# Low-rank terms applied to the tokens in the first attention, and the quantised weights finished and turned earlier

## The edit

The first attention multiplies its input by the three stacked low-rank matrices a once (48 rows), and adds a product with b to each projection of q, k and v; the term of the output projection is still added into its weights, in two pieces inside attn0. The loads of the tables move to ScalarE's queue, and the loads of the feed-forward's weights ahead of those of the attention. The vacated places in the norms get warming products and 14 steps of the quantisation; attn0 has the other 34, and qff none. norm1 turns the six fills of the gate weights; qff turns those of up before the first block of tokens, and those of down behind its gate and up products.

```diff
-EARLY, LATE = 4, 8
-QUANT = (8, 0, 0, (1, 1, 0, 1), (1, 1, 0, 1), (1, 0, 1, 1), (1, 1, 0, 1), (1, 0, 1, 1), (1, 1, 1, 1), (1, 1, 1, 2), (1, 1, 1, 1))
+QUANT = (5,1,2,(1,1,1,1),(1,1,1,1),(1,1,1,1),(1,1,1,1),(1,1,1,1),(1,1,1,1),(1,1,0,0),(0,0,0,0))
...
+        if beside_act is not None:
+            beside_act(act, 0)
         norm.diagonal(act)
         norm.affine(act)
+        if beside_act is not None:
+            beside_act(act, 1)
...
+        def project_low():
+            for k in range(KD):
+                mm = pe.matmul(acc_ps[0:RANKS, 0, :], a_in[:, k * RANKS:(k + 1) * RANKS], tokens(src, k), start=(k == 0), stop=(k == KD - 1))
+            mm.then_inc(low_full, 1)
+
         def project_qk(g):
             wait(pe, qk_kept, (0, 0, 1, 3)[g])
+            if g == 3:
+                pe.wait_ge(out_merged, 2)
             for s in range(2):
                 for k in range(KD):
                     at = s * L0_INNER + g * P
-                    mm = pe.matmul(qk_home[g][:, s * S:(s + 1) * S], w_in[:, k, at:at + P], tokens(src, k), start=(k == 0), stop=(k == KD - 1))
+                    pe.matmul(qk_home[g][:, s * S:(s + 1) * S], w_in[:, k, at:at + P], tokens(src, k), start=(s == 0 and k == 0), stop=False, skip_group_check=True)
+            if g == 0:
+                pe.wait_ge(low_kept, 1)
+            for s in range(2):
+                mm = pe.matmul(qk_home[g][:, s * S:(s + 1) * S], b_in[:, s * L0_INNER + g * P:s * L0_INNER + (g + 1) * P], low[:, :], start=False, stop=True, skip_group_check=True)
             mm.then_inc(qk_full, 1)
 
         def project_v(t):
             for k in range(KD):
-                mm = pe.matmul(v_home[t], tokens(src, k)[:, t * P:(t + 1) * P], w_in[:, k, 2 * L0_INNER:3 * L0_INNER], start=(k == 0), stop=(k == KD - 1))
-            mm.then_inc(v_full, 1)
+                pe.matmul(v_home[t], tokens(src, k)[:, t * P:(t + 1) * P], w_in[:, k, 2 * L0_INNER:3 * L0_INNER], start=(k == 0), stop=False)
+            pe.matmul(v_home[t], low[:, t * P:(t + 1) * P], b_in[:, 2 * L0_INNER:3 * L0_INNER], start=False, stop=True).then_inc(v_full, 1)
+
+        def out_low(n):
+            pe.wait_ge(qk_kept, 3)
+            wait(pe, out_merged, n)
+            for i in range(2):
+                mm = pe.matmul(proj_ps[:, i * D:(i + 1) * D], a_out[:, (2 * n + i) * P:(2 * n + i + 1) * P], b_out[:, :], start=True, stop=True)
+            mm.then_inc(out_low_full, 1)
...
+        project_low()
...
+            if u < 2:
+                out_low(u)
...
+        act.wait_ge(low_full, 1)
+        act.activation(low[:, :], acc_ps[0:RANKS, 0, :], ACT.Copy, scale=1.0 / RANK).then_inc(low_kept, 1)
...
+        def merge_out(n):
+            dve.wait_ge(out_low_full, n + 1)
+            w = w_out[:, 2 * n:2 * n + 2, :]
+            dve.scalar_tensor_tensor(w, proj_ps[:, :].rearrange("p (k n) -> p k n", n=D), 1.0 / RANK, w, ALU.mult, ALU.add).then_inc(out_merged, 1)
...
+            if u < 2:
+                merge_out(u)
...
-        for d, source in tables:
-            sp.dma_start(d, source).then_inc(loaded, 16)
...
+        keep_warm(pe, warm, full, full[:, :], 6)
         pe.wait_ge(table_kept, 1)
         pe.wait_ge(windowed, 1)
         for m in range(KD):
             mm = pe.matmul(out_ps[:, m, :], table[:, m * P:(m + 1) * P], features[:, :], start=True, stop=True)
         mm.then_inc(fused, 1)
+        keep_warm(pe, warm, full, full[:, :], 3)
...
+        for d, source in tables:
+            act.dma_start(d, source).then_inc(loaded, 16)
...
-class Lora:
...
+    def turn(self, pe, which):
+        for f in which:
+            dst, rows, tiles = self.fills[f]
+            pe.wait_ge(self.weights.quantised, 3 if f < self.n_gate else 6 if f < self.n_up else 8)
+            wait(pe, self.kept, f - 1)
+            for t, tile in enumerate(tiles):
+                w = tile.shape[0]
+                mm = pe.transpose(self.ps[0:rows, f % 2, t * w:(t + 1) * w], tile, self.ident[0:w, 0:w])
+            mm.then_inc(self.turned, 1)
+
+    def keep(self, act, which):
+        for f in which:
+            dst, rows, tiles = self.fills[f]
+            act.wait_ge(self.turned, f + 1)
+            n = sum(t.shape[0] for t in tiles)
+            bank = self.ps[0:rows, f % 2, 0:n]
+            if len(dst.shape) == 3:
+                bank = bank.rearrange("p (t n) -> p t n", n=P)
+            act.activation(dst, bank, ACT.Copy).then_inc(self.kept, 1)
...
         begin(pe, after)
         turn_x(0)
         turn_x(1)
-        pe.wait_ge(weights.quantised, 6)
-        for f in range(n_up):
-            turn_weights(f)
-            keep_warm(pe, gu_ps[:, 3, 0:S], ident, tokens(src, 0), 1)
+        turner.turn(pe, range(turner.n_gate, turner.n_up))
+        keep_warm(pe, gu_ps[:, 3, 0:S], ident, tokens(src, 0), 3)
         turn_xq(0)
         gate_up(0)
-        keep_warm(pe, x_ps[:, 0, 0:S], ident, tokens(src, 0), 5)
-        pe.wait_ge(weights.quantised, 8)
-        for f in range(n_up, len(fills)):
-            turn_weights(f)
         turn_xq(1)
+        turner.turn(pe, range(turner.n_up, len(turner.fills)))
         gate_up(1)
...
-        for f in range(n_up):
-            keep_weights(f)
+        turner.keep(act, range(turner.n_gate, turner.n_up))
         keep_xq(0)
         gate(0)
-        for f in range(n_up, len(fills)):
-            keep_weights(f)
         keep_xq(1)
+        turner.keep(act, range(turner.n_up, len(turner.fills)))
         gate(1)
...
-        weights.steps(dve, LATE)
...
-    prefetch = [(got_consts, const_loads), (got_lora_out, lora_out_loads), (got_lora, lora_loads), (got_quant, [(raw[:, :], dram["w_quant"])]), (got_l1, l1_loads), (got_local, local_loads)]
+    prefetch = [(got_consts, const_loads), (got_quant, [(raw[:, :], dram["w_quant"])]), (got_lora, lora_loads), (got_l1, l1_loads), (got_local, local_loads)]
...
+    warm_ps = start.psum("warm_ps", [P, BANK])
+
+    tok = token_features(nc, started, dram, xn, no_bias, prefetch, warm_ps[:, 0:P], full)
 
     @start.tensor
     def _(pe):
-        lora.products(pe, range(0, 2))
+        pe.wait_ge(zeroed, 1)
+        keep_warm(pe, warm_ps[:, 0:P], full, full[:, :], 14)
 
     tok_norm = layer_norm(nc, "tok_norm", tok.done + loads_ready(got_consts, const_loads), norms, xn, h, gamma=tok_g, beta=tok_b,
-                          beside_pe=lambda pe, i: lora.products(pe, ([2], [3], [])[i]),
-                          beside_dve=lambda dve, i: lora.sums(dve, ([], [0, 1], [], [2])[i]))
+                          beside_dve=lambda dve, i: quantiser.steps(dve, (0, 4, 0, 4)[i]), warming=WARMING)
     norm0 = layer_norm(nc, "norm0", tok_norm.done, norms, h, xn,
-                       beside_pe=lambda pe, i: lora.products(pe, ([4, 5], [6], [7])[i]),
-                       beside_dve=lambda dve, i: (lora.sums(dve, ([3], [4, 5], [6], [7])[i]), quantiser.steps(dve, (EARLY, 0, 0, 0)[i])))
+                       beside_dve=lambda dve, i: quantiser.steps(dve, (2, 4, 0, 0)[i]), warming=WARMING)
     start.free()
-    attn0 = quad_attention(nc, "attn0", norm0.done + lora.done, xn, h, split(l0[:, 0:L0_IN_COLS], KD, None),
-                           split(l0[:, L0_IN_COLS:L0_IN_COLS + L0_OUT_COLS], None, D), ident, causal, L0_HD ** -0.5, quantiser)
-    norm1 = layer_norm(nc, "norm1", attn0.done, norms, h, xn, warming=WARMING)
-    qff = quantised_feed_forward(nc, norm1.done, quantiser, xn, h, raw, quantiser.scaled_raw, ident)
+    attn0 = quad_attention(nc, "attn0", norm0.done + loads_ready(got_lora, lora_loads), xn, h, split(l0[:, 0:L0_IN_COLS], KD, None),
+                           split(l0[:, L0_IN_COLS:L0_IN_COLS + L0_OUT_COLS], None, D), ident, causal, L0_HD ** -0.5, quantiser,
+                           a_in, b_in, a_out, b_out)
+    turner = WeightTurner(nc, quantiser, raw, quantiser.scaled_raw, ident)
+    norm1 = layer_norm(nc, "norm1", attn0.done, norms, h, xn, warming=WARMING,
+                       beside_pe=lambda pe, i: turner.turn(pe, ((0, 1, 2), (3,), (4, 5))[i]),
+                       beside_act=lambda act, i: turner.keep(act, ((0, 1, 2), (3, 4, 5))[i]))
+    qff = quantised_feed_forward(nc, norm1.done, quantiser, turner, xn, h, ident)
...
-        quantiser.unscaling(pool, range(0, 6))
+        quantiser.unscaling(pool, range(0, 8))
...
-        "l0_a_in": np.stack([x[f"L0_attn_a{c}"] for c in "qkv"], 1),
-        "l0_b_in": np.concatenate([spread(x[f"L0_attn_b{c}"].T) for c in "qkv"], 1),
+        "l0_a_in": packed(np.concatenate([x[f"L0_attn_a{c}"] for c in "qkv"]).T),
+        "l0_b_in": np.concatenate([np.pad(spread(x[f"L0_attn_b{c}"].T), ((0, 0), (i * L0_INNER, (2 - i) * L0_INNER))) for i, c in enumerate("qkv")]),

```

More of the change, by code:

```diff
@@ L40 @@
 RANK = 16
+RANKS = 3 * RANK
 FF = 682
@@ L253, in affine, with layer_norm @@
                            scale=self.gamma[:, k:k + 1]).then_inc(self.s.normed, 1)
-def layer_norm(nc, name, after, norms, src, dst, gamma=None, beta=None, beside_pe=None, beside_dve=None, warming=(0, 0, 0), twice=False):
```

(88 more changed lines are left out.)

## The program it belongs to

```python
def lora_linear(x, w, a, b):                       # rank 16
    return x @ w.T + LORA_SCALING * (x @ a.T @ b.T)
def fp4_linear(x, w):                              # blocks of 16, levels 0 .. 6
    return jnp.einsum('bsk,nk->bsn', fp4_quant_dequant(x), fp4_quant_dequant(w))
h = _L0_tok_ref(...)          # embedding, 3-token window features, fusion, norm
h = h + _L0_attn_ref(_layernorm(h))   # 16 heads of 16, causal; q, k, v, out are lora_linear
h = h + _L0_ffn_ref(_layernorm(h))    # silu(gate) * up, down: three fp4_linear, 256 x 704
h = h + _L1_attn_ref(_layernorm(h))   # 16 heads of 64, full
h = h + _L1_ffn_ref(_layernorm(h))    # 6 layers: local attention and gated feed-forward
```

## Where the time went without the edit

| | before |
|---|---|
| time, median of 2 runs (lowest to highest) | 656.58 us (656.19 to 656.97) |
| the profiled execution's own time | 656.77 us |
| its span (cores 648.5 to 655.0) | 655.0 us |
| PE busy | 609.4 us (93%) |
| VectorE, ScalarE, GpSimd busy | 408.0, 322.3, 167.0 us |
| chain that ended last, by engine | PE 76%, DVE 15%, ACT 3%, issue 3% |
| last table of tok on chip | 9.58 us from the span's start |
| TensorE busy, 0 to 150 us | 122.91 us |
| VectorE busy, 0 to 150 us | 89.71 us |

### Profiler output for the unedited kernel

How to read it: one execution, slowest core, us unless ns; L and a number is a source line. 1 busy time by engine, 2 the same in 40 slices (tenths; PEclk the granted TensorE clock), 3 DMA queues, 4 the chain that set the end, 5 groups by cost and what they waited for, 6 DMA issues and landing times.

```text
span 655.0 us, 11974 instructions; the slowest of 8 cores (648.5 to 655.0 us)
## 1 busy us (share of the span) xinstructions
PE 609.4 (93%) x4160; PEld 441.9 (67%) x4160; DVE 408.0 (62%) x1364; ACT 322.3 (49%) x995; POOL 167.0 (25%) x206
## 2 busy tenths in 40 slices
PE   6898878897999799999999999999999999999997
PEld 2454545675566465798578867796679757985787
DVE  3277693851565359844885389636973598448853
ACT  1215442412445327753676267734774377636762
POOL 1022120101000045312640156015611453126400
PEclk9999778989999899999999999999999999999999
DMA  6950000000600005520353014320452055103100
GB/s 184 329 174 1 1 0 2 0 1 0 258 1 1 1 8 171 201 69 7 91 223 124 9 37 170 167 73 14 158 202 74 0 171 201 67 1 115 64 2 18
DMA packets 19498, 55.45 MB, mean 85 GB/s; under 512 B 11575, under 2 KB 16447, under 8 KB 16879
## 3 DMA queue, kind: packets, MB, share of 16 engines
q1 hardware_dynamic: 19439, 54.69, 24.6%
HBM read 51.27 MB, written 0.26 MB: 79 GB/s over the span
## 4 chain that ended last, share of the span: by engine, by line
PE 76%; DVE 15%; issue 3%; ACT 3%; DMA 1%; SPq 1%; POOL 0%; DVEq 0%; POOLq 0%; ACTq 0%
PE lay_score_ps L910 7%; PE lay_pt_ps L844 4%; PE lay_turn_ps L910 4%; PE lay_proj_ps L879 4%; PE lay_acc_ps L879 3%; PE lay_proj_ps L804 3%; PE lay_score_ps L799 3%; DVE lay_probs L1034 3%; PE lay_val_ps L918 2%; PE lay_acc_ps L918 2%; PE lay_score_ps L827 2%; PE lay_val_ps L858 2%; PE lay_turn_ps L814 2%; DVE lay_qk_rot L1075 2%; PE lay_val_ps L866 2%
## 5 line engine op out<-in xcount | busy, mean ns | idle before, releaser
L1152 POOL TENSOR_TENSOR lay_rnorm<-lay_rnorm,expo 128x8 f32<-128x8 f32 x48 | 82.7, 1724 | 3.5
L969 ACT ACTIVATE lay_probs<-lay_probs,lay_neg_max 128x128 f32<-128x128 f32 x192 | 74.5, 392 | 4.4 <-DVE lay_neg_max L1034 4.4
L804 PE MATMUL lay_proj_ps<-att,xr 128*128 128x512 f32 x144 | 69.1, 602 | 0.4 <-DVE xr L245 0.4
L1034 DVE CUSTOM_DVE_ANT_0 lay_probs<-lay_score_ps,local_mask,lay_rnorm 128x128 f32<-128x128 f32 x192 | 57.6, 347 | 12.1 <-PE lay_score_ps L827 11.6
L1147 POOL TENSOR_SCALAR lay_rnorm<-lay_ssq 128x8 f32<-128x8 f32 x48 | 15.6, 324 | 134.8 <-DVE lay_ssq L1063 101.4
L910 PE MATMUL lay_score_ps<-lay_xn,w_ff 128*128 128x128 f32 x384 | 46.8, 275 | 0.0
L978 ACT ACTIVATE lay_probs_t<-lay_pt_ps 128x256 f32<-128x256 f32 (+1 forms) x72 | 32.6, 453 | 27.7 <-PE lay_pt_ps L844 26.9
L910 PEld LDWEIGHTS lay_score_ps<-lay_xn,w_ff 128*128 128x128 f32 x384 | 44.8, 192 | 0.0
L949 ACT ACTIVATE lay_sq<-lay_proj_ps 128x512 f32<-128x512 f32 x36 | 21.3, 591 | 44.3 <-PE lay_proj_ps L804 44.3
L804 PEld LDWEIGHTS lay_proj_ps<-att,xr 128*128 128x128 f32 x144 | 25.0, 190 | 22.3 <-issue 21.1
L230 POOL TENSOR_TENSOR tower_norm_rstd<-tower_norm_var,expo 128x2 f32<-128x2 f32 x5 | 3.5, 699 | 141.2 <-DVE tower_norm_var L225 107.7
(11 more groups left out here) (258 smaller groups left out, 1388.8 us busy)
## 6 DMA issues: line engine op xcount, KB each, us to landing
att<-in_w SPq DMA_DIRECT2D x5, 3072.0 KB, 12.0
w_ff<-in_w_ff SPq DMA_DIRECT2D x6, 2304.0 KB, 9.0
att<-in_w SPq DMA_DIRECT2D x5, 1024.0 KB, 4.8
tower_l<-in_l_w SPq DMA_DIRECT2D x1, 4096.0 KB, 28.5
att<-in_w SPq DMA_DIRECT2D x1, 4096.0 KB, 15.2
lay_v_shift<-lay_v_sb SPq DMA_DIRECT2D x48, 64.0 KB, 2.0
tower_raw<-in_w_quant SPq DMA_DIRECT2D x1, 2240.0 KB, 17.4
tower_spare<-in_l_w SPq DMA_DIRECT2D x1, 2048.0 KB, 9.5
```

Of the source, the lines that this page charges most:

```text
L804: mm = pe.matmul(bank, of_half(k, part, True), w, start=(k == 0), stop=(k == KD - 1))
L969: act.activation(probs[:, p % PROBS, j, t, :], probs[:, p % PROBS, j, t, :], ACT.Exp, bias=neg_max[:, p % PROBS, j, t:t + 1], scale=-1.0, ...
L1034: dve.tensor_tensor_reduce(probs[:, p % PROBS, j, t, :], score_ps[:, j, half(t)], mask[:, t, :], rnorm[:, g % 2, t, head:head + 1], 3e38, ...
L1152: pool.tensor_tensor(rnorm[:, g % 2, t, :], rnorm[:, g % 2, t, :], expo[:, :], ALU.pow).then_inc(rnorm_ready.sem, 1)
```

## Forecast, written ahead of the run

TensorE sets the pace in the first 155 us, except VectorE in the middle of the first attention. Start -13, attention +2, norm1 +1, feed-forward -8.5 sum to -18.5 us; 638.5 us predicted, range 632 to 646.

## Timing with the edit

New time over old: 0.994, so faster.

| | before | changed |
|---|---|---|
| ratio of the times, with 95% interval | 1 | 0.994 (0.9912 to 0.9968) |
| lowest time in all rounds | 656.19 us | 650.71 us |
| undisturbed die of the profiled execution, median of its cores | 651.5 us | 642.9 us |
| same die, fastest and slowest core | 650.3, 655.0 us | 636.1, 650.5 us |

The change makes the kernel 0.6% faster, about 4 us, where 18 us were forecast. In the profiled execution of the changed kernel cores 0 and 1 were held at a lower clock from about 120 to 300 us, a disturbance that the ratio leaves out, so what follows is read from die 1.

A forecast was written before the change was run, and what follows sets the result against it.

The forecast's parts named there:

- The start: Ahead of the first attention: token stage slightly earlier and faster, tok_norm and norm0 7.5 to 8 us each; -13 us.
- The first attention: About 8 us of new TensorE products, mostly hidden in a 5 us wait or under VectorE's 34 steps; +2 us.
- norm1: The norm behind the first attention takes six fills, partly waiting for ScalarE's copies; +1 us.
- The quantised feed-forward: Second gate and up product starts about 13 us behind stage's start instead of 21.7, half the fills; -8.5 us.
- The rival that was named: Start at lower level, throttle into attention; start gains some 5 us, feed-forward 5; 647 us, within 2% (chance 0.20).

## Review

### Why the prediction was wrong

It forecast 638.5 us, 18 us less than before, and the kernel gained 4 us (ratio 0.994, 0.9912 to 0.9968). The main cause: the start did not become 13 us shorter on the cores that set the time, because the tables of the token stage now share the DMA engines with the 2,240 KB of quantised weights, come late, and find TensorE at the lower of its two levels (1.87 us instead of 1.02 for the same product). Of the 14 us by which the slowest cores miss the forecast, 11 to 12 are the start's. With the six table loads put back ahead of the weights, and nothing else changed, the kernel took 647.1 us beside 653.0 for the changed kernel and 656.9 for the one before: ratios of 0.983 and 0.995. That is 5.9 us of the loss. The rest of the start stayed lost there, because on two of eight cores the token stage ran mostly at the lower level (12.0 and 11.6 us instead of 7.2) though their tables were in use by 9.0 us; the slowest began the attention at 38.6 us.

- **The start, forecast at -13 us: the step that failed.** It assumed a slightly earlier token stage at the upper level on every core, and two norms of 7.5 to 8 us each instead of 24 together. The norms nearly did that: on the slowest core of each of two traces of the changed kernel they took 17.0 and 17.8 us, 7.3 and 6.5 less than before. What failed was the stage ahead of them. The tables came 3.4 and 1.8 us later than before, and the stage behind them took 2.7 us more (12.8 instead of 10.1), so of the start only 1.2 and 2.0 us were gained. TensorE idled for 5.7 and 6.4 us between the opening warming and the tables, and that stage then ran at a granted clock of 0.50, which is the 1.2 GHz level; 4.4 us of it are warming products. Over all cores the tables were in use anywhere from 8.3 to 15.7 us (8.3 to 10.6 before), and the attention started anywhere from 32.2 to 44.7. Where they came by 8.8 us and the level held, the stage took 7.2 us and the attention started at 32.2 and 32.3 us: the mechanism was right, and the condition for it was missed.
- **That both parts count was shown apart.** With 32 opening warming products in place of 14 the tables were in use from 9.9 to 14.5 us, but the stage behind them took 7.2 us on seven cores of eight; what that is worth in time was not measured on an ordinary chip. With the tables early and no warming at all the kernel took 650.6 us, 3.6 us more than with it. With early tables and 22 opening products every core started the attention at 31 to 33 us, as forecast. That kernel, too, was timed only on a chip where the stages behind the change were slow on some cores, so that the forecast time would have come with it is not shown.
- **The loads.** On a late core of the changed kernel, from 3 to 13 us, the queue with the tables moved 0.54 MB in 18.8% of the engines' time, and the other queue, with the weights, 1.82 MB in 67.7%. The Trainium skill, "DMA: Bandwidth & Descriptors", section "Issuing engines are not separate DMA queues", says that transfers started by different engines interleave on the same 16 DMA engines, and that issuing from several saves only the issue time. The traces agree: both queues moved data in the same 10 us, the last table issue ended near 3.5 us instead of near 5.3, and the tables came up to 5 us later all the same. Whether the second queue or the place of the weights ahead costs more was not tried alone.
- **The level.** The same product took 1.02 us behind 1.15 us of idling and 1.86 us behind 6.4 us. The Trainium skill, "TensorE: Matmul & The Clock Gate", section "HAM oscillation — how this bites in real kernels", describes waits for DMA that send the array back to half rate; by this rule a late table costs twice, and the traces of the late cores agree. A late table is not the only way there: a core with its tables in use at 8.9 us, behind 1.9 us of idling, ran the first product in 1.02 us and the next at the lower level. Why stays open.
- **The first attention, forecast at +2 us: right in direction, mis-sized.** It was +3.7 and +4.6 us on the slowest cores (57.9 to 61.6, and 57.4 to 62.0). The new products were thought to hide in a wait of 5 us for the first division and under VectorE's rounding steps. That wait was 2.35 us on both slowest cores, and VectorE did not set the end of the stage: it had 44.1 us of work in 62.0, TensorE 53.8, and VectorE waited 7.3 us for the last product, 3.5 before. With the low-rank products left out the stage took 52.8 to 53.1 us on seven cores of eight, instead of 59.5 to 61.8: 6.5 to 9 us of the products' 10.5 to 12 us of busy time show, where 2 were forecast. Without them the stage is some 5 us shorter than before the change, so it grew by only some 4: among what else changed, its first eight products ran at the upper level (2.00 us, 3.75 before), and VectorE's own work fell by 0.7 us.
- **norm1, forecast at +1:** +1.5 on both slowest cores. The variance products wait for a fill that waits for ScalarE's copy.
- **The quantised feed-forward, forecast at -8.5:** -9.2 to -9.3 on every undisturbed core (44.6 to 35.4). The mechanism was right: the second set of gate and up products started 14.2 us behind the stage's start on the slowest core of the first trace, 13 forecast and 21.7 before. That gives 7.5 us. The other 1.8 us were luck: those sixteen products took 4.9 us instead of 6.7, at a granted clock of 1.00 instead of 0.75, which the forecast did not count and whose cause stays open. The term is more than the whole gain.
- **The rival that was named**, a start at the lower level plus a throttle that follows the denser work into the attention, at 647 us, had its first half right. The second half is not borne out: on the slowest cores the granted clock in the attention was 0.86 and 0.83, 0.85 before, and with all warming ahead of the attention left out the attention took 60.5 to 63.7 us, no less than the 59.5 to 62.1 with it. That rival still left 5 us of the start and 5 of the feed-forward, and the range ended at 646: both took a typical core's start for the slowest one's.

### What to carry to other kernels

On eight cores a change at the start is worth what it gives the core whose loads come last: read the landing times of all cores, not of one. Small loads that the first products wait for belong ahead of large ones, and a burst that lifts TensorE's level must last until they land. Ahead of moving work under another engine's, compare the busy times of both in that stage: where TensorE already had 46 of 58 us and VectorE 45, most of what TensorE got showed.

### What the runs showed of the hardware that was not expected

- The same loads in the same program were in use from 8.3 to 15.7 us on the eight cores of one execution when two queues were filled at once, and from 7.5 to 9.0 us with one queue and the small loads first.
- Idle time alone did not decide TensorE's level: one core kept the upper level across 3.27 us of idling behind a warming of 9.4 us, another lost it in the second product behind only 1.89 us of idling and a warming of 6.0 us.
- With the tables first another load comes to the front. On a core with early tables, whose tok_norm starts at 15.16 us, the chain runs through the landing of the quantised weights at 19.44 us, for which the VectorE steps in tok_norm wait; the two norms then took 17.1 us instead of the 15 to 16 that were forecast. The last four steps, in norm0, took 2.9 us and end behind the product that the norm's scaling waits for.
